# The last chunk's softmax reciprocals spread by a TensorE matmul, in a transformer layer on eight cores

**Profiler page.** One profiled execution on the slowest core, in us unless ns is written; L12 is line 12 of the kernel. 1 busy time (PEld: TensorE's weight loads), 2 busy tenths in 40 slices (PEclk: granted clock), 3 DMA queues, 4 the chain that ended last, 5 costly groups with the idle time before them and its releaser, 6 DMA issues.

```text
span 243.6 us, 5457 instructions; the slowest of 8 cores (242.3 to 243.6 us)
## 1 busy us (share of the span) xinstructions
PE 238.0 (98%) x1840; PEld 165.4 (68%) x1840; DVE 186.8 (77%) x660; ACT 160.3 (66%) x318; POOL 133.3 (55%) x140
## 2 busy tenths in 40 slices
PE   5999999999999999999999999999999999999989
PEld 2578989877767566566976766768676576564854
DVE  7777883798798898999686696989989999830322
ACT  7555758717776786876755877686837968896110
POOL 5201314799979691944306886797316383755530
DMA  5673979005965310455830002576951314013142
GB/s 141 204 165 116 257 203 192 1 0 126 213 149 135 84 28 2 125 127 155 190 98 2 10 21 75 152 192 175 187 154 31 106 35 137 5 30 85 36 129 89
DMA packets 20348, 26.58 MB, mean 109 GB/s; under 512 B 4320, under 2 KB 11104, under 8 KB 20320
## 3 DMA queue, kind: packets, MB, share of 16 engines
q1 hardware_dynamic: 20176, 26.22, 42.6%
q10 hardware_dynamic: 144, 0.01, 0.1%
HBM read 8.79 MB, written 2.36 MB: 46 GB/s over the span
## 4 chain that ended last, share of the span: by engine, by line
PE 79%; DVE 10%; SPq 5%; DMA 2%; issue 2%; POOL 1%; ACT 0%; POOLq 0%; DVEq 0%; ACTq 0%
PE ring_ps L616 17%; PE ring_ps L604 16%; PE av_ps L714 13%; PE ring_ps L698 10%; PE ring_ps L681 10%; DVE ring_ps L902 7%; PE av_ps L725 6%; PE ring_ps L629 4%; SPq L548 4%; DMA rec<-rscratch 2%; PE ring_ps L749 2%; PE ring_ps L741 1%; DVE mx L902 1%; SPq L556 1%; DMA rscratch<-sums 1%
## 5 line engine op out<-in xcount | busy, mean ns | idle before, releaser
L902 DVE CUSTOM_DVE_ANT_0 ring_ps<-ring_ps,causal 128x128 f32<-128x128 f32 (+3 forms) x256 | 117.7, 520 | 12.5 <-PE ring_ps L681 11.3
L681 PE MATMUL ring_ps<-k_stack,q_stack 62*128 62x256 f32 (+2 forms) x256 | 52.4, 354 | 0.7 <-issue 0.6
L698 PE MATMUL ring_ps<-q_stack,k_stack 64*128 64x256 f32 (+2 forms) x256 | 52.0, 355 | 0.3 <-DVE mx L902 0.3
L698 PEld LDWEIGHTS ring_ps<-q_stack,k_stack 64*128 64x128 f32 x256 | 32.0, 185 | 16.5 <-issue 7.1
L681 PEld LDWEIGHTS ring_ps<-k_stack,q_stack 62*128 62x128 f32 x256 | 32.0, 185 | 12.7 <-issue 4.5
L773 ACT ACTIVATE p_first<-ring_ps 128x512 f32<-128x512 f32 x64 | 34.4, 605 | 3.0 <-PE ring_ps L698 2.8
L902 DVE DVE_READ_ACCUMULATOR2_ANT mx<- 128x1 f32 x256 | 35.8, 140 | 0.0
L773 ACT ACTIVATE p_second<-ring_ps 128x384 f32<-128x384 f32 x64 | 27.9, 495 | 3.1 <-PE ring_ps L698 2.9
L725 PE MATMUL av_ps<-causal 128*128 128x512 bf16 x76 | 20.2, 420 | 2.5 <-POOL xa_lo L1005 2.5
L1024 POOL TENSOR_SCALAR_AFFINE_SELECT p_second<-p_second 128x512 f32<-128x512 f32 x16 | 10.4, 651 | 20.0 <-ACT p_second L773 20.0
L773 ACT ACTIVATE p_third<-ring_ps 128x512 f32<-128x512 f32 x32 | 18.2, 609 | 3.3 <-PE ring_ps L698 3.3
(11 more groups left out here) (154 smaller groups left out, 616.4 us busy)
## 6 DMA issues: line engine op xcount, KB each, us to landing
q_stack<-parts_q SPq DMA_DIRECT2D x24, 256.0 KB, 4.3
k_stack<-parts_k SPq DMA_DIRECT2D x24, 256.0 KB, 4.4
x_in<-in_x SPq DMA_DIRECT2D x8, 256.0 KB, 5.2
y<-in_x SPq DMA_DIRECT2D x4, 512.0 KB, 5.6
num<-av_sb SPq DMA_DIRECT2D x64, 32.0 KB, 2.0
rec<-rscratch SPq DMA_DIRECT2D x8, 256.0 KB, 3.9
out_x<-y SPq DMA_DIRECT2D x8, 256.0 KB, 2.8
trig_sb<-in_trig SPq DMA_DIRECT2D x1, 512.0 KB, 7.5
```

Source lines behind the costliest of these rows:

```text
L681: last = nc.tensor.matmul(bank[:, 2 * P * a:2 * P * a + keys], q_stack[n % 2][rows, slot, P * qt:P * qt + P], k_stack[n % 2][rows, slot, 0 ...
L698: last = nc.tensor.matmul(exp_view(group, u)[:, h, :], k_stack[n % 2][rows, slot, P * kt:P * kt + P], q_stack[n % 2][rows, slot, q0:S], st ...
L902: last = nc.vector.tensor_tensor_reduce(out=bank[:, col:col + keys], in0=bank[:, col:col + keys], in1=causal[:, S - keys:S], scale=1.0, sc ...
```

**Timings so far.**

| | before |
|---|---|
| median of 3 runs | 245.22 us (245.03 to 245.26) |
| profiled execution, its own time | 245.33 us |
| its span, slowest core (all cores 242.3 to 243.6) | 243.6 us |
| granted TensorE clock, every core | 1.0 |
| TensorE busy | 238.0 us (98%) |
| VectorE busy | 186.8 us (77%) |
| ScalarE busy | 160.3 us (66%) |
| GpSimd busy | 133.3 us (55%) |
| chain that ended last: PE, DVE, SyncE's queue, DMA | 79%, 10%, 5%, 2% |

**Computes.**

```python
xn = layernorm(x)
Q, K, V = xn @ Wq.T + bq, xn @ Wk.T + bk, xn @ Wv.T + bv      # Q and K then rotated (RoPE)
w = softmax(causal(Q @ K.T / 4))                              # per head
attn = (w @ V) @ Wo.T + bo
r = sigmoid(mix(xn, mu_r) @ W_r.T)                            # mix with the token before
ffn = r * (square(relu(mix(xn, mu_k) @ W_k.T)) @ W_v.T)
out = x + attn + ffn
```

**Patch.** For the last batch's second chunk alone, the DRAM write and read back are replaced by a DMA of the reciprocals into 8 partitions of `x_in` and one fp32 matmul with a 0/1 matrix `spreads`. VectorE multiplies the result in PSUM with `num`, and the half units `O0+` and `O1+` of the last batch become fp32 products, two matmuls each, with Wo's chunk loaded anew. The last group's gathers are issued by ScalarE. The whole table `AT` is new, as is part of the division of helper steps between VectorE and GpSimd; of it the end of the program is shown.

```diff
-    "recip": [505, 642, 851, 944, 1124, 1251, 1399, 1458],
-    "spread": [617, 687, 857, 965, 1133, 1279, 1413, 1460],
-    "spread_read": [660, 717, 900, 1013, 1217, 1297, 1437, 1470],
+    "recip": [504, 653, 851, 949, 1143, 1253, 1416, 1462],
+    "spread": [578, 655, 863, 955, 1158, 1262, 1419],
+    "spread_read": [668, 678, 895, 1009, 1189, 1330, 1443],
+    "rows": [1465],
+    "B": [1477],
+    "normalize_last": [1481],
-    "R0": [158, 269, 691, 1449],
-    "R0+": [165, 277, 699, 1459],
+    "R0": [162, 270, 690, 1455],
+    "R0+": [164, 278, 695, 1463],
-    "F0": [205, 460, 1035, 1456],
-    "F0+": [207, 466, 1042, 1457],
-    "F1": [157, 359, 1029, 1453],
-    "F1+": [163, 363, 1039, 1461],
-    "O0": [795, 1089, 1373, 1480],
-    "O0+": [797, 1095, 1386, 1487],
-    "O1": [767, 1084, 1381, 1472],
-    "O1+": [772, 1093, 1383, 1488],
+    "F0": [209, 463, 1041, 1453],
+    "F0+": [213, 468, 1044, 1460],
+    "F1": [168, 361, 1030, 1435],
+    "F1+": [170, 366, 1036, 1438],
+    "O0": [796, 1092, 1380, 1470],
+    "O0+": [798, 1097, 1385, 1484],
+    "O1": [769, 1087, 1375, 1480],
+    "O1+": [775, 1095, 1389, 1485],
...
-    "copy": [..., 1434, 1450],
+    "copy": [..., 1436, 1454],
-    "sum": [..., 1441, 1452],   "num": [..., 1417, 1445, 1454],
+    "sum": [..., 1448, 1456],   "num": [..., 1395, 1430, 1458],   "num_last": [1454.5],
-    "attn_hi": [..., 1464, 1484],   "attn_lo": [..., 1468, 1486],
+    "attn_hi": [..., 1377, 1461],   "attn_lo": [..., 1382, 1466],   "load_o": [1390],
-    "warm": [..., 249, 251, 1463, 1466, 1467, 1469, 1475, 1477,
-        1478, 1479, 1482, 1483, 1485, 1490, 1493, 1494, 1496, 1497, 1498, 1499, 1500, 1501, 1502, 1503],
+    "warm": [..., 222, 253, 256, 1459, 1468, 1472, 1473, 1475, 1478,
+        1482, 1483, 1487, 1490, 1491, 1493, 1494, 1495, 1496, 1497, 1498, 1499, 1500, 1501, 1502, 1503],
...
+        def gather(queue, g):
+            c, e = divmod(g, 2)
+            for j in range(GH):
+                first, at = 64 * e + 16 * j, 32 * j
+                queue.dma_start(num[first:first + 16, c, :].bitcast(F32), av_sb[at:at + 16, e, :]).then_inc(gathered[g], 16)
...
+                elif name == "load_o":
+                    sp.wait_ge(rope_done, 2 * B)
+                    sp.dma_start(last_o, wo[:, 1, :]).then_inc(o_in, 16)
+                elif name == "rows":
+                    sp.wait_ge(recip_done[1], B)
+                    sp.wait_ge(full["T0"], B)
+                    sp.wait_ge(full["T1"], B)
+                    sp.dma_start(x_in[0:SLOTS, 0:2, :].rearrange("h b (a t) -> h (b a) t", t=64), sums[1][:, :]).then_inc(rows_in, 16)
...
+            def last_tokens(bank, a0):
+                pe.wait_ge(free["B"], 1)
+                pe.wait_ge(o_in, 16)
+                for half in range(2):
+                    at = P * (a0 + half)
+                    last = nc.tensor.matmul(bank[:, D * half:D * half + D], rec[:, 1, at:at + P], last_o,
+                                            start=False, stop=half == 1)
+                return last
...
+                elif name in ("O0", "O1") and n == B - 1 and half == 1:
+                    last = last_tokens(bank, 2 * int(name[1]))
...
+                elif name == "B":
+                    pe.wait_ge(rows_in, 16)
+                    pe.wait_ge(spreads_step, 3)
+                    pe.wait_ge(spreads_step, 3)
+                    claim("B", k)
+                    nc.tensor.matmul(bank_of("B", k), spreads[:, :], x_in[0:SLOTS, 0:2, :].rearrange("h b t -> h (b t)"), start=True, stop=True).then_inc(full["B"], 1)
...
+                elif name == "num_last":
+                    act.wait_ge(av_copied, GROUPS)
+                    act.wait_ge(full[last_of(("O0", "O1"), B - 2)], B - 1)
+                    gather(act, NG - 1)
...
+                elif name == "normalize_last":
+                    for g in (2, 3):
+                        dve.wait_ge(gathered[g], GATHER * B)
+                    dve.wait_ge(full["B"], 1)
+                    dve.wait_ge(attn_lo[1], B - 1)
+                    nc.vector.tensor_tensor(rec[:, 1, :], bank_of("B", 0), num[:, 1, :].bitcast(F32),
+                                            ALU.mult).then_inc(free["B"], 1)
```

More of the change, by code:

```diff
@@ L71 @@
-    "spread_read": [660, 717, 900, 1013, 1217, 1297, 1437, 1470],
[L72 to L89, removed]
-    "R0": [158, 269, 691, 1449],
-    "R0+": [165, 277, 699, 1459],
-    "R1": [108, 222, 714, 1274],
-    "R1+": [123, 232, 722, 1277],
-    "F0": [205, 460, 1035, 1456],
-    "F0+": [207, 466, 1042, 1457],
-    "F1": [157, 359, 1029, 1453],
-    "F1+": [163, 363, 1039, 1461],
-    "O0": [795, 1089, 1373, 1480],
-    "O0+": [797, 1095, 1386, 1487],
@@ L117 @@
-    "load_k": [130, 133, 135, 138, 142, 145, 313, 317, 320, 324, 384, 389, 650, 653, 655, 665, 682, 720, 1033,
-        1037, 1043, 1046, 1053, 1061],
-    "max": [176, 177, 180, 181, 182, 183, 185, 196, 197, 200, 201, 202, 213, 214, 215, 238, 239, 245, 258, 259,
[9 rows of a table removed]
-    "turn": [184, 187, 189, 191, 193, 194, 195, 203, 206, 208, 209, 212, 220, 225, 233, 246, 250, 254, 264, 268,
[10 rows of a table removed]
-    "high": [219, 299, 369, 442, 511, 590, 681, 768, 849, 937, 1014, 1114, 1166, 1247, 1311, 1375],
-    "low": [223, 303, 372, 444, 515, 592, 702, 770, 858, 943, 1018, 1127, 1172, 1250, 1315, 1377],
@@ L142 @@
-    "exp_pe": [242, 243, 244, 257, 260, 266, 280, 281, 283, 284, 298, 325, 330, 331, 335, 341, 342, 351, 355, 356,
[9 rows of a table removed]
-    "exp": [248, 252, 255, 263, 273, 275, 286, 289, 292, 295, 321, 332, 336, 340, 343, 347, 354, 358, 360, 362,
[9 rows of a table removed]
-    "mask": [270, 308, 345, 365, 391, 396, 403, 410, 428, 454, 479, 483, 501, 530, 544, 549, 579, 608, 616, 643,
[7 rows of a table removed]
-    "copy": [386, 431, 513, 581, 669, 778, 850, 907, 1030, 1092, 1190, 1224, 1331, 1382, 1434, 1450],
-    "send_hi": [221, 304, 373, 455, 516, 593, 692, 771, 852, 942, 1020, 1126, 1173, 1249, 1314, 1378],
@@ L172 @@
-    "send_lo": [227, 310, 379, 447, 522, 600, 713, 775, 861, 945, 1027, 1130, 1178, 1256, 1322, 1387],
-    "blank_q": [1, 152],
-    "blank_k": [0, 272],
-    "blank_v": [5],
[L176 to L179, removed]
-    "w_lo": [29, 31, 35, 47, 54, 84, 101, 140, 170],
-    "shares": [14],
-    "wide": [97],
-    "bias": [173],
-    "bias_add": [178],
-    "read_QA": [61, 150, 327, 796],
-    "mul_QA": [68, 154, 349, 798],
@@ L187 @@
-    "read_QB": [59, 146, 318, 756],
-    "mul_QB": [62, 149, 323, 777],
-    "read_KA": [89, 168, 404, 865],
-    "mul_KA": [111, 172, 461, 868],
-    "read_KB": [112, 166, 591, 948],
-    "mul_KB": [115, 190, 598, 956],
-    "warm": [4, 7, 10, 13, 16, 19, 21, 27, 30, 33, 34, 36, 38, 40, 249, 251, 1463, 1466, 1467, 1469, 1475, 1477,
-        1478, 1479, 1482, 1483, 1485, 1490, 1493, 1494, 1496, 1497, 1498, 1499, 1500, 1501, 1502, 1503],
+    "aggr": [19, 80, 154, 494],
+    "rstd": [21, 84, 161, 507],
@@ new lines @@
+    "T0": [35, 104, 225, 686],
+    "T1": [38, 101, 211, 688],
+    "rope_add_q": [73, 165, 386, 850],
+    "rope_add_k": [117, 245, 618, 994],
+    "split_q": [77, 176, 489, 901],
+    "split_q_lo": [115, 208, 559, 921],
+    "split_k": [122, 268, 654, 1026],
+    "split_k_lo": [127, 290, 663, 1034],
+    "read_V0": [98, 167, 621, 980],
+    "read_V1": [105, 156, 692, 927],
+    "read_K0": [75, 202, 510, 878],
+    "read_K1": [100, 153, 667, 1142],
+    "square": [112, 229, 719, 1270],
+    "ksq_hi": [124, 236, 793, 1276],
@@ new lines @@
+    "ksq_lo": [141, 318, 864, 1404],
+    "read_R0": [173, 281, 705, 1469],
+    "read_R1": [119, 248, 726, 1286],
+    "read_F0": [220, 472, 1050, 1471],
+    "read_F1": [175, 370, 1043, 1464],
+    "load_y": [57, 144, 1069, 1336],
+    "y_bias": [196, 646, 1116, 1451],
+    "y_gate": [234, 683, 1136, 1474],
+    "recip": [504, 653, 851, 949, 1143, 1253, 1416, 1462],
+    "spread": [578, 655, 863, 955, 1158, 1262, 1419],
+    "spread_read": [668, 678, 895, 1009, 1189, 1330, 1443],
+    "rows": [1465],
@@ new lines @@
+    "B": [1477],
+    "normalize_last": [1481],
+    "read_O0": [802, 1101, 1399, 1486],
+    "read_O1": [779, 1098, 1393, 1489],
+    "QA": [43, 123, 310, 787],
+    "QA+": [60, 140, 323, 791],
+    "QB": [52, 120, 315, 750],
+    "QB+": [55, 143, 319, 752],
+    "KA": [67, 152, 387, 852],
+    "KA+": [79, 155, 391, 856],
+    "KB": [48, 133, 574, 935],
+    "KB+": [62, 158, 577, 941],
+    "V0": [70, 125, 609, 959],
+    "V0+": [87, 159, 613, 963],
+    "V1": [83, 130, 679, 915],
+    "V1+": [99, 147, 684, 919],
@@ new lines @@
+    "K0": [65, 190, 497, 860],
+    "K0+": [71, 195, 505, 866],
+    "K1": [74, 116, 644, 1127],
+    "K1+": [92, 135, 651, 1133],
+    "R0": [162, 270, 690, 1455],
+    "R0+": [164, 278, 695, 1463],
+    "R1": [106, 230, 713, 1273],
+    "R1+": [114, 237, 720, 1279],
+    "F0": [209, 463, 1041, 1453],
[5 more added lines that the diff above has]
+    "O1": [769, 1087, 1375, 1480],
@@ new lines @@
```

(97 more changed lines are left out.)

**Predicted.** TensorE's instruction stream was taken to bound the end: 0.4 us added by the fp32 work, up to 0.5 us back from F1, a tail of about zero, and 0.2 us from reordering gave 245.0 us, range 243.6 to 246.4.

**Effect.** Run time went down by 0.62%.

| | before | changed |
|---|---|---|
| median | 245.12 us (245.00 to 245.26) | 243.73 us (243.69 to 243.92) |
| ratio to before, 95% interval | | 0.9938 [0.9921, 0.9956] |
| span of the profiled execution, slowest core (all cores) | 243.6 us (242.3 to 243.6) | 241.9 us (241.2 to 241.9) |

The account below looks back on a forecast made before the run.

Parts of the forecast that it names:

- the DRAM round trip, 5.8 us of transfer: Last reciprocals' write and read back: removing these 5.8 us gains nothing, because TensorE stays occupied with filler matmuls meanwhile.
- the swap: TensorE's last section: fp32 products (1.9 us) and spreading matmul (0.9 us) replace 2.4 us with stalls, adding 0.4 us.
- filler matmuls, whose result nobody reads, end the span: Behind the last products: a tail of 28 fillers, about 6.1 us, covers the stores and ends the span.
- the rest gives back 0.7 us: F1's 12 matmuls before the last attention give back up to 0.5 us; the new order elsewhere is allowed 0.2 us.
- TensorE's own list bounds the end: End of the kernel: TensorE's instruction stream bounds it, not the transfer; summed rows arrive near 229.7, so no stall.

**Why the prediction was right in the time's range and wrong about the source of the gain.**

The prediction gave 245.0 us, 0.1 us below the kernel before, in a range of 243.6 to 246.4; 243.73 us were measured, 0.13 us inside its lower edge. That it fell into the range was partly luck: the sum had 0.1 us of gain where 1.4 us came, and it had the gain in the wrong places.

**That the DRAM round trip, 5.8 us of transfer, would bring nothing by itself: right.** With only the spreading matmul and the fp32 products put into the old order, and the last gathers on ScalarE behind the sums, the kernel took 245.65 us against 244.98 for the kernel before on that chip, ratio 1.0023 [1.0007, 1.0038].

**That the swap costs TensorE 2.8 us of matmuls for 2.4 us of products and stalls, 0.4 us added: about right.** The changed kernel's chain has 1.05 us for the spreading matmul (0.9 forecast) and 1.73 us for the products (1.9 forecast), 2.78 us together, and no wait. In the kernel with the old order and the swap, TensorE's work from the start of the last copy to the last filler was 0.3 us longer than before.

**That filler matmuls, whose result nobody reads, end the span, and not the last store: right.** Without the 28 behind the last products the changed kernel took 240.50 us.

**That the rest gives back 0.7 us (0.5 for F1, half of the feed-forward's second product, moved before the last attention, 0.2 for the new order elsewhere): this is the term that was mis-sized.** On the median core the last copy comes 0.31 us sooner, although 12 F1 matmuls of 0.12 us, 1.4 us, now stand before it; that is 1.7 us gained up to there instead of 0.7. By the traces it takes both moves. F1 moved alone put the last copy 0.67 us later and made no difference to the time, 245.26 us, ratio 1.0015 [0.9998, 1.0032]; beside the swap in the old order it made none either (246.38 against 246.35 us). The new order elsewhere brings the third copy of the last batch 1.07 us sooner (218.84 against 219.91), and in that order TensorE's gaps before the last copy are 1.4 us (core 0), as long as F1, where they were 0.8 us: a kernel with the new order up to the third copy, but F1 left behind the last attention, starts its last copy at 223.16 us on the median core, and so does the changed kernel, with F1 already done.

**That TensorE's own list bounds the end and not the path of the transfer, so that the stalls go with the swap and the order of the queues counts for nothing: this step failed.** The sum has no term for the queues, and gives no reason for that. SyncE issued eight gathers, about 0.6 us each, around the transfer of the last sums of exponentials, which the reciprocals wait for: the third group's before it and the last group's behind. With the sums put ahead and the last four gathers moved to ScalarE's queue, and nothing else, the kernel took 244.29 us, ratio 0.9964 [0.9948, 0.9979], with the DRAM path and the fp32r products in place: 0.7 us by the medians (244.98 before on that chip). The reciprocals left 1.0 us sooner on the median core, and TensorE's last section fell from 2.4 to 1.5 us, without a single fp32 matmul added. With these queues in the old order the swap on top costs 1.4 us (245.65 against 244.29, same chip), since no stalls are left for it to remove against its added work.

**The main cause of the measured 1.4 us is therefore the new order, the last chunk's queue order with it, and not the swap.** In the changed kernel TensorE never waits behind the last copy, and F1's work is no longer there. Against the kernel with the swap and the same queues but the old order, its last copy starts at the same time (223.16 and 223.17 us on the median core), its closing fillers 1.5 us sooner, and it takes 243.73 us where that one took 245.65. With the whole new order and these queues but the DRAM path put back the kernel took 244.08 us, ratio 0.9957 [0.9943, 0.9971]: 1.05 of 1.39 us. Most of this the queue order reaches alone (0.9964), so with the DRAM path no gain of the rest of the new order is shown. The swap in front of that adds 0.3 us by the medians (0.9938 against 0.9957), but the two intervals overlap, and the two kernels were not timed side by side; this remainder is likely, since TensorE's waits of 1.1 and 0.2 us before the products are gone with it, but not shown. So the swap is a loss of 1.4 us in the old order and at best a small gain in the new one.

**The parts do not add up one by one, and the runs show why.** Two things hold the end: TensorE's list of matmuls, and the path from the last copy through SyncE's queue. The new order up to the third copy, alone, brought that copy a microsecond sooner and made the kernel slower, 246.88 us, ratio 1.0056 [1.0037, 1.0075]. SyncE was issuing without a gap from 218.4 us on, as it did in the kernel before; one of its issues took 1.31 us instead of 0.56, so the reciprocals left at 228.83 instead of 228.26 us (core 0). TensorE waited up to 1.58 us for them, and on three cores its granted clock then fell, on one of them from 1.00 to 0.50; by the executions' times that made up most of the slowdown, but even the executions that kept the clock (245.5 to 246.3 us) were no faster than before. An earlier copy is worth something only when the path behind it has been shortened, by the queues or by the swap. In the other direction the swap, which frees TensorE from that path, earns nothing while the work before is no sooner.

The Trainium skill, in "DMA: Bandwidth & Descriptors", section "Issuing engines are not separate DMA queues", says that issuing from several engines saves only the issuing engine's own time, "usually small relative to the DMA itself". The first half agrees with these traces: in the changed kernel ScalarE took 2.82 us to issue four gathers where SyncE took 2.47, and what is saved is SyncE's time. On the second half the measurement decides: one gather lands 2.0 us after its issue and a group of four costs 2.4 us of issuing, and taking that off SyncE's path, with the sums put ahead, was worth 0.7 us of the kernel by the medians, ratio 0.9964.

Not tried: the changed kernel with its gathers put back on SyncE's queue, so it is open whether it needs the queue change at all; and the changed kernel with F1 put back, so what F1's place is worth in the new order is read from the traces alone. Which of the many moves in the earlier batches bring the microsecond is open too. One that shows in the trace is the bias addition to `y` on GpSimd (2.4 us), which stood ahead of a mask of the first batch and no longer does: that batch's fourth copy starts at 101.09 instead of 102.50 us on the median core. But the copy after it is later in the new order (122.49 against 114.88), so that gain is not carried straight through.

**What to carry to other kernels.**

When a transfer seems to bound the end, look first at what its queue was doing before it: eight small issues of 0.6 us stood around one that everything waited for, and reordering them was worth more than replacing the transfer. When two things hold the end together, freeing one pays only as far as the other lets it (here 0.7 us for the queues, nothing for the earlier copies alone), so change them together and time each alone. A small set-up step belongs where its engine has a gap: 0.9 us of building a constant on GpSimd ahead of a mask cost 0.7 us of the kernel more than building it behind the last mask, while in the new order, where GpSimd had a gap at that place, the mask behind it came only 0.16 us later.

**What the runs showed of the hardware that was not expected.**

A short wait near the end could cost TensorE its clock. In the kernel with only the early part of the new order, core 1 waited 1.58 us, then 0.22 us, before its closing products; the granted clock was 1.00 (2.4 GHz) until 237 us, 0.50 (1.2 GHz) from 238 to 240 us, and 1.00 again from 242 us on. Its 22 closing fillers took 5.83 us instead of 4.92, and its last products came 0.21 us apart instead of 0.12. Three of the eight cores of that execution had a mean clock of 0.993 and spans of 245.0 to 245.4 us; the others, one of which had waited 1.5 us as well, kept their clock and ended by 243.6. The Trainium skill, in "TensorE: Matmul & The Clock Gate", section "What's actually happening", says that "the default state is throttled, and activity releases the throttle"; the rows agree: the clock fell behind the wait and came back while the closing fillers ran. What the fillers between the steps are worth no run here measured; the 28 behind the last product cost 3.2 us (243.73 against 240.50 without them) and protect nothing that the runs show.
